# Attention kernel with three-product float32 matmuls: probability transposes on half the rows, and a new order of projections, expansion tiles and low parts

### What does this kernel compute?

```python
def _mha(x, qw, qb, kw, kb, vw, vb, pw, pb, rel):      # x: 128 channels, sequences of L = 56
    q, k, v = (conv1x1(w, b, x) for each of them)       # 4 heads of 128
    att = einsum('bhndi,bhndj->bhnij', q, k) * HD ** (-0.5)
    att = softmax(att + bias[None, None], axis=-1)       # bias: relative positions, from rel
    out = einsum('bhnij,bhndj->bhnid', att, v)
    # the output is laid out as (i, n*d) and read again as channels: a reshape, no transpose of heads
    out = out.reshape(Bx, Hx, Wx, NH * HD).transpose(0, 3, 1, 2)
    return conv1x1(pw, pb, out) + x

ax, ay = split(x, 2, axis=1)
ax, ay = _mha(ax, ...), _mha(ay transposed, ...) transposed back
net = conv1x1(cp_w, cp_b, concatenate([ax, ay], axis=1)) * ls1 + x
h = gelu(conv1x1(m1_w, m1_b, net))                       # 256 -> 512
out = conv1x1(m2_w, m2_b, h) * ls2 + net                 # 512 -> 256
```

### Which lines change?

The transposes of the probabilities become 16 of 56 rows each instead of 8 of 120 rows: the two heads on the lower and the upper half of the partitions go to two PSUM banks (`h`), where before each bank held one half of the sequences (`kk`). The high and low parts become one tile each, written through a view by parity of the head (`parity`). `weigh` waits for both high parts at its start and for both low parts only before the third product, which is now the one with the low part of the probabilities. In the first step of a phase the projection of head 3 stands right behind that of head 2, and the expansion tiles 2 and 3 behind both; ScalarE and VectorE take the results in that order, with the fourth hidden tile behind the high and low parts of the probabilities. In the start-up the output bias of the first branch uses another bank and is computed earlier.

```diff
--- before.py
+++ after.py
@@ -92,8 +92,8 @@
         row_sum = sb("row_sum", [QR, 16])
         row_rec = sb("row_rec", [QR, 16])
         prob = sb("prob", [QR, 16, PAD])
-        pt_hi = [sb(f"pt{k}_hi", [P, 2, NH * L], F32R) for k in range(2)]
-        pt_lo = [sb(f"pt{k}_lo", [P, 2, NH * L], F32R) for k in range(2)]
+        pt_hi = sb("pt_hi", [P, 2, 2, NH * L], F32R)
+        pt_lo = sb("pt_lo", [P, 2, 2, NH * L], F32R)
 
 
 
@@ -177,6 +177,7 @@
         summed = sem("summed")
         inverted = sem("inverted")
         prob_made = sem("prob_made")
+        turned = sem("turned")
         pt_done = sem("pt_done")
         pthi_made = sem("pthi_made")
         ptlo_made = sem("ptlo_made")
@@ -248,8 +249,13 @@
             return part[:, k].rearrange("p m h (s a) i -> p s h m (a i)", a=2)[:, sq]
 
         def probs_of(ps):
-            by_head = ps[:, :].rearrange("p (n r) -> p n r", r=PAD)[:, :, 0:L]
-            return by_head.rearrange("p n (i m) -> p n m i", m=NH)
+
+            return ps[:, 0:QW].rearrange("p (n i m) -> p n m i", n=8, m=NH)
+
+        def parity(part, h):
+
+            return part[:, :, :, :].rearrange("p k a (g h c) -> p (k a g) h c", g=2, h=2)[:, :, h].rearrange(
+                "p n (m i) -> p n m i", m=NH)
 
         def weighed_ps(kk, sq):
             return ps_z[2 * kk + sq][:, 0:2 * NH * L].rearrange("p (h m n) -> p h m n", h=NH, m=NH)
@@ -423,6 +429,7 @@
                 b = 1 - BR0
                 if q == 0 and hs == 0:
                     pe.wait_ge(olo_prep, NH)
+                    pe.wait_ge(obias_prep, 1)
                     query_weights(1, b, ps_mlp[0])
                 if q in (1, 2):
                     n = 2 * (q - 1) + hs
@@ -455,30 +462,37 @@
                     pe.wait_ge(z1_out, 2 * s)
                     pe.wait_ge(z0_lo_made, 2 * s)
                     pe.wait_ge(z1_lo_made, 2 * s)
-                for kk in range(2):
-                    for n in range(4):
-                        pair, hp = n // 2, n % 2
-                        first = 8 * hp + 4 * kk + 2 * pair
-                        last = nc.tensor.transpose(ps_pt[kk][:, n * P:n * P + QR],
-                                                   prob[:, first:first + 2, :].rearrange("p s j -> p (s j)"),
-                                                   ident[0:QR, 0:QR])
-                    last.then_inc(pt_done, 1)
+
+                pe.sem_inc(turned, 1)
+                last = [None, None]
+                for n in range(8):
+                    first = 8 * (n % 2) + 2 * (n // 2)
+                    for h in range(2):
+                        rows = slice(PAD * h, PAD * h + L)
+                        last[h] = nc.tensor.transpose(ps_pt[h][:, n * L:(n + 1) * L],
+                                                      prob[rows, first:first + 2, :].rearrange("p s j -> p (s j)"),
+                                                      ident[rows, rows])
+                for h in range(2):
+                    last[h].then_inc(pt_done, 1)
 
             def weigh(s, hs):
                 pe.wait_ge(xthi_made, s + 1)
                 pe.wait_ge(xtlo_made, s + 1)
+                pe.wait_ge(pthi_made, 2 * s + 2)
                 for kk in range(2):
-                    pe.wait_ge(pthi_made, 2 * s + kk + 1)
-                    pe.wait_ge(ptlo_made, 2 * s + kk + 1)
                     if kk == 0 and known(s):
                         pe.wait_ge(o_out, 4 * s)
+                    elif kk == 0:
+                        pe.wait_ge(olo_prep, NH)
                     for pair in range(2):
-                        for n, (x_part, p_part) in enumerate(((xt_lo, pt_hi), (xt_hi, pt_lo), (xt_hi, pt_hi))):
+                        for n, (x_part, p_part) in enumerate(((xt_lo, pt_hi), (xt_hi, pt_hi), (xt_hi, pt_lo))):
+                            if (kk, pair, n) == (0, 0, 2):
+                                pe.wait_ge(ptlo_made, 2 * s + 2)
                             for sq in range(2):
                                 at = slice(PAD * sq, PAD * sq + L)
                                 to = ps_z[2 * kk + sq][:, 0:2 * NH * L].rearrange("p (n a i) -> p n a i", a=2, i=LQ)
                                 last = mm(to[:, :, pair, :], x_part[at, hs, 2 * kk + pair, :],
-                                          p_part[kk][at, pair, :].rearrange("p (n i) -> p n i", i=LQ),
+                                          p_part[at, kk, pair, :].rearrange("p (n i) -> p n i", i=LQ),
                                           start=(n == 0), stop=(n == 2))
                     last.then_inc(z_done, 1)
 
@@ -582,10 +596,10 @@
                     second_branch(q, 0)
                 if prev is not None:
                     project(s, 0, prev[0], 2, 1 - buf)
-                if c is not None and known(c):
-                    expand(c - 1, (2, 3))
                 if prev is not None:
                     project(s, 0, prev[0], 3, 1 - buf)
+                if c is not None and known(c):
+                    expand(c - 1, (2, 3))
                 probs_t(s + 1)
 
                 s = 2 * q + 1
@@ -645,13 +659,12 @@
                 output_weight(br0, h, ps_ow[h])
             for h in range(NH):
                 first_query(1, br0, h)
+            pe.wait_ge(olo_prep, 1)
+            output_bias(br0, ps_mlp[0])
             for h in range(2, NH):
                 pe.wait_ge(u_out, NH + h - 1)
                 output_weight(br0, h, ps_ow[h])
-            pe.wait_ge(u_out, NH + 3)
-            output_bias(br0, ps_z[2])
             pe.wait_ge(pads_zeroed, 2)
-            pe.wait_ge(obias_prep, 1)
             pe.wait_ge(u_out, 2 * NH)
             probs_t(0)
             for q in range(7):
@@ -739,12 +752,11 @@
                                      score[:, :, :].rearrange("p h n -> p (h n)"), ACT.Exp).then_inc(exped, 1)
 
             def probs_hi(s):
-                for kk in range(2):
-                    act.wait_ge(pt_done, 2 * s + kk + 1)
+                for h in range(2):
+                    act.wait_ge(pt_done, 2 * s + h + 1)
                     if known(s):
-                        act.wait_ge(z_done, 2 * s + kk - 1)
-                    nc.scalar.activation(pt_hi[kk][:, :, :].rearrange("p a (h m i) -> p (a h) m i", m=NH, i=LQ),
-                                         probs_of(ps_pt[kk]), ACT.Copy).then_inc(pthi_made, 1)
+                        act.wait_ge(z_done, 2 * s)
+                    nc.scalar.activation(parity(pt_hi, h), probs_of(ps_pt[h]), ACT.Copy).then_inc(pthi_made, 1)
 
             def z_out(s, hs, buf):
                 for kk in range(2):
@@ -820,13 +832,12 @@
                     second_branch(q, 0)
                 if prev is not None:
                     project_out(s, 2, *prev)
+                    project_out(s, 3, *prev)
                 if c is not None and known(c):
                     hidden(c - 1, 2, ps_mlp[0])
+                probs_hi(s + 1)
+                if c is not None and known(c):
                     hidden(c - 1, 3, ps_mlp[1])
-                if prev is not None:
-                    project_out(s, 3, *prev)
-                probs_hi(s + 1)
-                if c is not None and known(c):
                     nc.scalar.activation(warm[:, :], cols[:, 0:1], ACT.Exp)
 
                 s = 2 * q + 1
@@ -980,14 +991,12 @@
                                         ALU.mult).then_inc(prob_made, 1)
 
             def probs_lo(s):
-                for kk in range(2):
-                    dve.wait_ge(pthi_made, 2 * s + kk + 1)
+                for h in range(2):
+                    dve.wait_ge(pthi_made, 2 * s + h + 1)
                     if known(s):
-                        dve.wait_ge(z_done, 2 * s + kk - 1)
-                    nc.vector.tensor_tensor(pt_lo[kk][:, :, :].rearrange("p a (h m i) -> p (a h) m i", m=NH, i=LQ),
-                                            probs_of(ps_pt[kk]),
-                                            pt_hi[kk][:, :, :].rearrange("p a (h m i) -> p (a h) m i", m=NH, i=LQ)
-                                            .bitcast(F32), ALU.subtract).then_inc(ptlo_made, 1)
+                        dve.wait_ge(z_done, 2 * s)
+                    nc.vector.tensor_tensor(parity(pt_lo, h), probs_of(ps_pt[h]), parity(pt_hi, h).bitcast(F32),
+                                            ALU.subtract).then_inc(ptlo_made, 1)
 
             def weighed_lo(s, hs, buf):
                 for kk in range(2):
@@ -1084,14 +1093,14 @@
                     columns_hi(q + 1, 1)
                 if prev is not None:
                     add_low(s, 2, *prev)
+                    add_low(s, 3, *prev)
                 if c is not None and known(c):
                     hidden_hi(c - 1, 0, 2)
                     hidden_lo(c - 1)
                     hidden_hi(c - 1, 2, 1)
+                probs_lo(s + 1)
+                if c is not None and known(c):
                     hidden_hi(c - 1, 3, 1)
-                if prev is not None:
-                    add_low(s, 3, *prev)
```

(14 more changed lines are left out.)

### Where does the old version spend its time?

The page is one execution under the profiler, slowest core; times in us unless marked ns, Lnnn a source line. Parts: engine busy times, 40 slices in busy tenths (PEclk is TensorE's granted clock), DMA queues, the critical chain, the costliest instruction groups (busy, mean ns, idle before and its releaser), DMA issues.

```text
span 1772.2 us, 51766 instructions
## 1 busy us (share of the span) xinstructions
PE 1747.7 (99%) x17328; PEld 1612.9 (91%) x17328; DVE 1547.2 (87%) x2558; ACT 1217.9 (69%) x2396; POOL 713.6 (40%) x568
## 2 busy tenths in 40 slices
PE   8999999999999999999999999999999999999999
PEld 7778999999999999999999999999999999999888
DVE  7999888888888888888888888888888988888975
ACT  6767777676767777676767767676767777676732
POOL 2423434444343434444343434434343434434343
PEclk9999999999999999999999999999999999999999
DMA  5111121212111121212112121212112121212111
GB/s 149 38 43 48 58 69 52 73 47 73 48 60 62 57 67 52 73 47 75 44 56 67 57 67 51 74 47 69 50 57 67 55 70 47 78 47 66 56 63 42
DMA packets 62336, 107.23 MB, mean 61 GB/s; under 512 B 8528, under 2 KB 42320, under 8 KB 62288
## 3 DMA queue, kind: packets, MB, share of 16 engines
q1 hardware_dynamic: 62144, 106.56, 19.3%
q10 hardware_dynamic: 144, 0.02, 0.0%
HBM read 80.86 MB, written 25.69 MB: 60 GB/s over the span
## 4 chain that ended last, share of the span: by engine, by line
PE 92%; DVE 6%; issue 1%; ACT 0%; POOL 0%; DVEq 0%; POOLq 0%; ACTq 0%
PE ps_mlp L388 12%; PE ps_mlp L390 12%; PE ps_mlp L389 12%; PE ps_s L447 11%; PE ps_z L510 10%; PE ps_z L480 9%; PE ps_s L388 6%; PE ps_z L462 5%; PE ps_z L512 5%; PE ps_s L390 5%; PE ps_s L389 5%; DVE z_parts L996 1%; DVE score L958 1%; DVE score L949 1%; DVE row_max L954 1%
## 5 line engine op out<-in xcount | busy, mean ns | idle before, releaser
L1186 POOL TENSOR_TENSOR x_lo<-xs,x_hi 128x448 fp32r<-128x448 f32 x112 | 134.4, 1200 | 486.6 <-DVE x_hi L943 477.1
L755 ACT ACTIVATE z_parts<-ps_z 128x448 fp32r<-128x448 f32 x448 | 207.5, 550 | 137.2 <-PE ps_z L480 135.1
L719 ACT ACTIVATE u<-ps_s,u_bias 128x448 f32<-128x448 f32 x442 | 268.9, 651 | 22.6 <-PE ps_s L390 22.6
L996 DVE TENSOR_TENSOR z_parts<-ps_z,z_parts 128x448 fp32r<-128x448 f32 x448 | 247.6, 615 | 0.0
L1191 POOL TENSOR_TENSOR xt_lo<-xt,xt_hi 128x512 fp32r<-128x512 f32 x112 | 186.0, 1662 | 145.8 <-ACT xt_hi L731 145.8
L510 PE MATMUL ps_z<-z_parts,o_hi 128*128 128x448 f32 x896 | 220.7, 368 | 5.6 <-DVE z_parts L996 5.6
L447 PEld LDWEIGHTS ps_s<-xs,u 128*56 128x56 f32 x7168 | 194.3, 132 | 18.2 <-issue 17.1
L447 PE MATMUL ps_s<-xs,u 128*56 128x56 f32 x7168 | 208.9, 216 | 0.7 <-ACT u L719 0.7
L779 ACT ACTIVATE ay<-ps_z,o_bias 128x112 f32 (+1 forms) x232 | 93.6, 470 | 139.5 <-PE ps_z L512 138.1
L510 PEld LDWEIGHTS ps_z<-z_parts,o_hi 128*128 128x128 f32 x896 | 167.2, 188 | 22.4 <-issue 9.1
L800 ACT ACTIVATE hid<-ps_mlp,cols 128x448 f32<-128x448 f32 x212 | 133.6, 631 | 71.3 <-PE ps_mlp L390 71.3
(11 more groups left out here) (161 smaller groups left out, 4619.1 us busy)
## 6 DMA issues: line engine op xcount, KB each, us to landing
xs<-xseq SPq DMA_DIRECT2D x112, 224.0 KB, 2.7
xt<-xtok SPq DMA_DIRECT2D x224, 112.0 KB
out<-net SPq DMA_DIRECT2D x106, 224.0 KB, 2.0
x_tail<-xtail SPq DMA_DIRECT2D x52, 448.0 KB, 3.5
out<-u SPq DMA_DIRECT2D x6, 224.0 KB, 1.9
xs<-xtail SPq DMA_DIRECT2D x2, 448.0 KB, 3.5
xt<-xtail SPq DMA_DIRECT2D x2, 448.0 KB, 3.8
ay<-wq SPq DMA_DIRECT2D x2, 256.0 KB, 4.0
```

Source lines behind the costliest of these rows:

```text
L719: nc.scalar.activation(u[:, :, h, :], bank[:, 0:BLK].rearrange("p (s i) -> p s i", i=L), ACT.Identity, bias=u_bias[:, br, h:h + 1]).then_i ...
L755: nc.scalar.activation(weighed(z_hi, buf, 2 * hs + kk, sq), weighed_ps(kk, sq), ACT.Copy).then_inc(made, 1)
L996: nc.vector.tensor_tensor(weighed(z_lo, buf, 2 * hs + kk, sq), weighed_ps(kk, sq), weighed(z_hi, buf, 2 * hs + kk, sq).bitcast(F32), ALU.s ...
```

### What were the times without the change?

| | |
|---|---|
| time, median of 3 | 1774.22 us (1773.5 to 1775.78) |
| the profiled execution | 1774.05 us, span 1772.2 us |
| TensorE matmul busy | 1747.7 us (99%) |
| TensorE weight load busy | 1612.9 us (91%) |
| VectorE busy | 1547.2 us (87%) |
| ScalarE busy | 1217.9 us (69%) |
| GpSimd busy | 713.6 us (40%) |
| chain that ended last | TensorE 92%, VectorE 6%, issue 1% |

### Did it help?

The edit saved 0.56% of the run time.

The changed kernel takes 1765.47 us (median of five, 1764.42 to 1766.15) beside 1775.7 us of the kernel before in the same comparison: ratio 0.9944, 95% interval 0.9933 to 0.9955, 10.2 us less. The profiled execution has a span of 1761.7 us, before 1772.2 us.

What follows compares the result with a forecast made beforehand. TensorE, busy in 99% of the span, was taken as the bound. Transposes less the change of layout give 25 us, the stall takes back about 8: 17 us faster, 1757 us, range 1738 to 1798.

Steps and rivals of the forecast that it cites:

- TensorE's time is what counts: Whole kernel: TensorE is busy in 99% of the span, so the time between its starts counts, 112 times over.
- The halves overlap and follow the columns: Transposes on TensorE: eight overlapping half-row pairs, time following 56 columns, need 0.5 us a step instead of 0.92.
- the change of layout: TensorE around the transposes: entering or leaving the halves of the array adds 0.2 us a step.
- The stall at VectorE's addition of the scores: Query products waiting for VectorE's addition of the scores: some 0.15 us in half of the steps, about 8 us lost.
- The step that failed: VectorE's work in the new order: it must only stay out of TensorE's way; no size given for the low parts.
- The rival, weight loads as the limit: Transposes: 128-column loads cost 0.105 us a pair or go singly, 0.84 us or more; about 1797 us; slower 0.33.
- The order of projections and expansion tiles: First step of a phase: the new order can recover little, since almost no row waits for VectorE or ScalarE.

### Why was the prediction right in direction and too high in size?

The main cause of the measured 10.2 us: the transposes of the probabilities run on the two halves of the array at once. From the first transpose to the scores it took 0.638 us a step instead of 0.924, 31.4 us over 110 steps. With the same sixteen transposes grouped by half, so that the upper half starts 0.30 us behind the lower one, it took 0.933 us and the kernel 1787.33 us, slower than before the change (ratio 1.0067).

- **TensorE's time is what counts.** The forecast went by the starts on an engine that is busy 99% of the span. It held: the differences of its stretches add up to 9.9 us of the 10.5 us of the span.
- **The halves overlap and follow the columns.** The forecast had 0.5 us for the transposes and 0.2 us for the change of layout on the array, 0.7 us instead of 0.92, or 25 us in all. The overlap was right, and both sizes were off, in opposite ways. The transposes took 0.638 us and not 0.5, which gives 15 us less: a pair starts every 0.0625 us and not every 0.054 us (0.115 x 56/120), so eight of them make 0.50 us and not 0.43, and the first pair and the way to the scores add 0.14 us where the forecast had 0.07. The change of layout took 0.1 us ahead of the transposes and not 0.2, which gives 11 us more. Together 31.4 - 10.8 = 20.6 us.
- **What the change of layout is.** Four matmuls of 128 rows ahead of half-row transposes take 0.53 us, ahead of full-row ones 0.44; with nothing but the added semaphore increment on the kernel before they took 0.44 too. The first weight load of the transposes starts 0.20 us behind the start of the last full-row matmul, where with full rows it was fetched ahead, at 0.03 us. The Trainium skill, "TensorEngine Tiling (Array Packing)", section Tiling Modes, says: "Changing tiling mode (not just tile) drains the TensorE". The trace agrees, with 0.1 us. The same section of the Trainium skill says that tiles load and multiply in parallel, and the trace agrees: a pair on two halves starts every 0.0625 us, as a single transpose does on one half.
- **The stall at VectorE's addition of the scores.** The forecast saw it: 0.15 us in half of the steps, 8 us. It came, 0.2 us in a quarter of the steps, 4.5 us. With the old order of that step put back it was gone (0.209 us from the last product to the queries), so the fourth hidden tile ahead of the addition is its cause.
- **The step that failed: the low parts.** The forecast said that what the new order moves on VectorE must only stay out of TensorE's way, and priced one such meeting, at the queries. It missed a second, 6.3 us inside the products. Before, TensorE waited for the low part of half the sequences ahead of the first pair of products and for that of the others only ahead of the seventh, 0.77 us after the first; now the third pair, 0.32 us after the first, needs both, and they are made from transposes that end together. In half of the steps VectorE isn't ready, and 0.17 us (behind a compression) or 0.06 us (behind expansion tiles) is lost. ScalarE's high parts end 1.72 us behind the first transpose in all of these steps; VectorE's low parts end 2.48 us behind it in the steps without a loss and 2.67 or 2.79 us in the others. With the low parts asked for 0.22 us later the wait was gone and the kernel took 1759.71 us.
- **The sum.** Adding the missed term to the forecast, 17 - 6 = 11 us, comes near what was measured, but by luck: the transposes gave 15 us less than forecast, the change of layout cost 11 us less and the stall some 4 us less, and these three cancel. The range of 1738 to 1798 us held the measured time, and would also have held the case that weight loads set the pace.
- **The rival, weight loads as the limit.** It fell. On one half the transposes start every 0.0625 us, each with its load of 128 columns, and a pair on two halves needs no more; the rival had 0.105 us a pair or more. The Trainium skill, "TensorE: Matmul & The Clock Gate", section "LDWEIGHTS (loading the stationary operand)", says that the columns and not the rows set the time of a load; the mean durations agree, 139 ns on 56 rows and 141 ns on 120. By the figure of that section of the Trainium skill, columns over 1.2 in nanoseconds, 128 columns would be an estimate of 107 ns each; starts 62.5 ns apart on one half contradict that for these transposes, and the measurement decides.
- **The order of projections and expansion tiles.** Alone, on the old transposes, it took 1777.56 us beside 1775.64 (ratio 1.0012), nothing gained, as forecast. With the new transposes but the old order the kernel took 1767.37 us beside 1775.64 (ratio 0.9958 [0.9941, 0.9975], with the new order 0.9944 [0.9933, 0.9955]): if the order is worth anything there, it is some 2 us, within the intervals. The stretches say 7.6 us less wait for the low parts and 4.2 us more at the queries.

What stays open: why VectorE is later in every second of these steps, and why the upper half, grouped, starts 0.30 us behind the lower one and not at once or at its end. No run puts another half-row instruction behind the full-row ones, so that the 0.1 us are the change of layout is argued, with the semaphore increment ruled out.

### What carries over to other kernels?

Where two heads or sequences lie on two halves of the partitions, small transposes are worth splitting into halves only if neighbours in the instruction stream lie on different halves: 0.64 us against 0.93 us for the same sixteen here. Count the change of layout (0.1 us each time it is entered from full-row work) and ask when both results are ready, because an engine that was never waited for comes into the path when two results that used to be needed in turn are needed together. With VectorE 87% busy, moving one 0.4 us operation on it behind another removed a wait of 0.27 us in a quarter of the steps and cost 21 us elsewhere, as it pushed GpSimd's next addition onto two VectorE operations that read two tensors each: follow a moved operation to all who wait for it, and to what then runs at the same time.

### What did the runs show of the hardware?

- A float32 transpose of 56 columns on half the rows starts 0.0625 us after its neighbour on the same half, whether or not the other half works at the same time; one of 120 columns on full rows every 0.10 us. So half-size transposes cost more than half (0.0625 us against 0.10 x 56/120 = 0.047), and two halves at once give a pair every 0.0625 us.
- Transposes on different halves don't keep the order of the program. With the eight of the lower half ahead of the eight of the upper half, the first of the upper half, ninth in the program, starts 0.30 us behind the first of all, and the eighth in the program, of the lower half, 0.48 us behind it.
- A late semaphore costs its lateness, if it is read from the weight loads. In one step the loads of the pair that waited started 0.27 us behind those of the pair before instead of 0.11, 0.16 us late, and the products took 0.15 us longer; in another step they started 0.17 us behind, 0.06 us late, and the products took 0.06 us longer. A matmul whose load wasn't fetched ahead has a longer record that starts with the load, 0.37 us instead of 0.27, so the next pair seems to come 0.21 us later instead of 0.11. The same 0.21 us stands at the start of the products in every step, behind the scores.
- An addition on GpSimd and one on VectorE, both with two inputs in SBUF, took 1989 and 1554 ns in a run where GpSimd's started during a VectorE subtraction with two such inputs, and 1155 and 612 ns where GpSimd's ran beside a VectorE maximum with one input and VectorE's ran alone. The Trainium skill, "SBUF — State Buffer", section "SBUF: two separate sides", tells of a port pair that a GpSimd operation and a VectorE operation with two SBUF inputs take by an exclusive lock, so that the later one waits. The trace agrees, within 0.14 us: GpSimd's addition ends 1.02 us behind the end of the subtraction (1.155 us alone), and VectorE's addition 0.48 us behind the end of GpSimd's (0.612 us alone), so both records are long by what stood ahead of them.
- A bare semaphore increment on TensorE ahead of the transposes cost nothing that shows (ratio 1.0008 [0.9998, 1.0017]).
